# The attention weights of a message group move from SBUF to PSUM in a two-layer graph network

**Profiler page.** One profiled execution on the slowest core, in us unless ns is written; L12 is line 12 of the kernel. 1 busy time (PEld: TensorE's weight loads), 2 busy tenths in 40 slices (PEclk: granted clock), 3 DMA queues, 4 the chain that ended last, 5 costly groups with the idle time before them and its releaser, 6 DMA issues.

```text
span 1727.6 us, 28342 instructions
## 1 busy us (share of the span) xinstructions
PE 1330.0 (77%) x8020; PEld 822.1 (48%) x8020; DVE 1249.4 (72%) x2952; ACT 547.5 (32%) x1572; POOL 1252.6 (73%) x1277
## 2 busy tenths in 40 slices
PE   4266778777888888654798888788888888788886
PEld 3122333333333333333566666566656666566665
DVE  7578899898989898765775666566565666666563
ACT  3478333333311111222432322333223322333221
POOL 3377777777777777773777777777777777777774
PEclk8677798989989899755898999899998999999998
DMA  3333233333333233331332223322233222332221
GB/s 107 74 71 70 70 74 73 73 75 72 73 71 76 72 75 74 74 76 41 81 80 75 71 73 78 84 75 71 73 82 80 76 73 73 84 78 74 72 75 48
DMA packets 144216, 128.17 MB, mean 74 GB/s; under 512 B 54323, under 2 KB 122675, under 8 KB 144052
## 3 DMA queue, kind: packets, MB, share of 16 engines
q0 software_dynamic: 40192, 86.90, 20.7%
q1 hardware_dynamic: 103428, 39.31, 8.8%
q10 hardware_dynamic: 432, 0.07, 0.0%
HBM read 120.92 MB, written 5.22 MB: 73 GB/s over the span
## 4 chain that ended last, share of the span: by engine, by line
POOL 40%; issue 15%; DVE 8%; PE 4%; SPq 2%; DMA 1%; ACT 1%; DVEq 1%; POOLq 0%; ACTq 0%
POOL work L659 40%; DVE big L1133 5%; PE ps L1614 2%; SPq L538 1%; DVE big L1104 1%; SPq L536 1%; DVEq L1096 1%; DMA w_sb<-vtab 1%; PE ps L1577 1%; PE ps L1602 0%; SPq L534 0%; DVE work L1089 0%; ACT ohT L744 0%; PE ps L1584 0%; DVE keep L1078 0%
## 5 line engine op out<-in xcount | busy, mean ns | idle before, releaser
L659 POOL DMA_INDIRECT work<-table,src_i x706 | 686.0, 972 | 239.8 <-issue 215.0
L650 POOL DMA_INDIRECT work<-table,src_i x550 | 550.9, 1002 | 212.1 <-issue 167.4
L1731 PE MATMUL ps<-keep,work 128*128 128x384 bf16 x2525 | 454.9, 331 | 2.2 <-DVE work L1369 1.4
L1744 PE MATMUL ps<-work 128*128 128x128 f32 x1616 | 243.6, 314 | 143.5 <-DMA work<-table,src_i 137.1
L1614 PE MATMUL ps<-big 128*17 128x512 f32 x800 | 282.6, 671 | 66.4 <-DVE big L1133 61.9
L1731 PEld LDWEIGHTS ps<-keep,work 128*128 128x128 bf16 x2525 | 251.9, 103 | 148.9 <-issue 7.9
L1744 PEld LDWEIGHTS ps<-work 128*128 128x128 f32 x1616 | 228.8, 225 | 170.2 <-issue 168.2
L1133 DVE SCALAR_TENSOR_TENSOR big<-ps,big 128x512 f32<-128x512 f32 x400 | 272.3, 739 | 2.6 <-PE ps L1602 1.1
L1390 DVE TENSOR_TENSOR big<-big,ps 128x128 f32 x404 | 116.5, 288 | 203.1 <-PE ps L1744 161.8
L881 ACT ACTIVATE ohT<-typ_f,row_f 128x128 f32<-128x128 int32 x202 | 70.1, 394 | 399.1 <-PE ps L1719 382.6
L1369 DVE TENSOR_TENSOR work<-selfs,proj 128x640 bf16<-128x640 int16 x250 | 116.8, 488 | 50.4 <-PE ps L1731 45.2
(11 more groups left out here) (185 smaller groups left out, 1345.6 us busy)
## 6 DMA issues: line engine op xcount, KB each, us to landing
work<-table,src_i POOLq DMA_INDIRECT x1256
typ_f<-typ_r SPq DMA_DIRECT2D x202, 64.0 KB
dstb<-dst_r SPq DMA_DIRECT2D x138, 64.0 KB
w_sb<-vtab SPq DMA_DIRECT2D x552, 1.0 KB
dstb<-src_r SPq DMA_DIRECT2D x101, 64.0 KB
table<-big SPq DMA_DIRECT2D x5, 360.0 KB, 3.8
out<-work SPq DMA_DIRECT2D x25, 64.0 KB
table<-keep SPq DMA_DIRECT2D x23, 64.0 KB
```

The source lines that it names most:

```text
L650: nc.gpsimd.indirect_dma_start(out=g0[:, gi % SL, t, :], out_offset=None, in_=table0, in_offset=bass.IndirectOffsetOnAxis(ap=src_i[:, tile ...
L659: nc.gpsimd.indirect_dma_start(out=g1[:, s, t, :], out_offset=None, in_=table1, in_offset=bass.IndirectOffsetOnAxis(ap=src_i[:, gi * G + t ...
L1731: last = mm(cols((6 + s % 2) * 512, 3 * D), ohx[:, c % OHS, j, :], split[:, b].rearrange("p k c -> p (k c)"), start=(b == 0), stop=(b == N ...
L1744: last = mm(cols((2 + s % 2) * 512 + t // S1 * B * W1, B * W1), g1[:, s, t, :], sel1[:, s % 2, t].rearrange("p b w -> p (b w)"), start=(t ...
```

**Old kernel.**

| | us |
|---|---|
| median of 3 runs | 1733.47 (1731.04 to 1737.03) |
| the profiled execution's own time | 1729.32 |
| its span in the profile | 1727.6 |
| VectorE busy in the span | 1249.4 (72%) |
| TensorE matmuls busy | 1330.0 (77%) |
| GpSimd busy | 1252.6 (73%) |

**Task.**

```python
def _L0_gnn_ref(x, edge_index, W, att_src, att_dst, bias):
    h = (x @ W).reshape(n, H, C)                       # H = 8, C = 16
    a_src = jnp.einsum('nhc,hc->nh', h, att_src)
    a_dst = jnp.einsum('nhc,hc->nh', h, att_dst)
    e = jax.nn.leaky_relu(a_src[src] + a_dst[dst], NEG_SLOPE)
    m = jax.ops.segment_max(e, dst, num_segments=n)
    ex = jnp.exp(e - m[dst])
    denom = jax.ops.segment_sum(ex, dst, num_segments=n)
    msg = h[src] * (ex / denom[dst])[:, :, None]
    return jax.ops.segment_sum(msg, dst, num_segments=n).reshape(n, H * C) + bias
...
h = jnp.maximum(_layernorm(x, axis=-1), 0.0)
x = x + _L0_gnn_ref(h, edge_index, ...)
h = jnp.maximum(_layernorm(x, axis=-1), 0.0)
x = x + _L1_gnn_ref(h, src, dst, edge_type_32, edge_weight1, ...)
```

**Patch.** The weights `pt` leave SBUF and lie in PSUM, in bank 0 behind the 64 columns of `ade`. The maximum writes them there and the multiply reads them from there, with the same shapes and types. `scores0` of a group now waits until the multiply of the group before is done (`s_msg`), where it waited for the maximum (`s_v0`).

```diff
-        pt = sb("pt", [P, G, H])
...
         ade = bank(0, G * H)
+        pt = bank(0, G * H, G * H).rearrange("p (t h) -> p t h", t=G)
...
                 dve.wait_ge(s_ade, gi + 1)
                 dve.wait_ge(got0[s], gathered0(gi))
-                nc.vector.tensor_tensor(out=pt[:], in0=g0[:, s, :, ROWF:ROW0],
+                nc.vector.tensor_tensor(out=pt, in0=g0[:, s, :, ROWF:ROW0],
                                         in1=ade.rearrange("p (t h) -> p t h", t=G), op=ALU.max).then_inc(s_v0, 1)
                 dve.wait_ge(s_v0, gi + 1)
                 nc.vector.tensor_tensor(
                     out=msg[:, s % 2].rearrange("p t (h c) -> p t h c", h=H),
                     in0=g0[:, s, :, 0:ROWF].rearrange("p t (h c) -> p t h c", h=H),
-                    in1=pt[:].unsqueeze(3).to_broadcast([P, G, H, HF]), op=ALU.mult).then_inc(s_msg, 1)
+                    in1=pt.unsqueeze(3).to_broadcast([P, G, H, HF]), op=ALU.mult).then_inc(s_msg, 1)
...
                 if gi:
-                    pe.wait_ge(s_v0, gi)
+                    pe.wait_ge(s_msg, gi)
```

**Estimate beforehand.** VectorE was taken to bound the dense work, small transfers and ScalarE the layer's last hundred microseconds. Terms summed to about zero, plus or minus 3 us, on a 3-run median, giving 1733.5 us, between 1727 and 1741.

**After the run.** About level: a run takes 0.31% more time than it did.

| | before | after |
|---|---|---|
| median, 17 runs each | 1732.10 us | 1735.67 us |
| lowest and highest | 1727.45 to 1737.03 | 1732.14 to 1745.35 |
| ratio to before | | 1.0031 (95% interval 1.0021 to 1.0041) |
| profiled execution, its span | 1729.32, 1727.6 us | 1734.50, 1732.8 us |

By the ratio the kernel became 5.4 us slower (1732.1 x 0.0031). The kernel before is told here by 17 runs, of which the table ahead of the prediction had three.

The account below looks back on a forecast made before the run.

Parts of the forecast that it names:

- no change: Whole kernel: time stays within 0.3% of before; chance 0.65.
- slower by over 0.3%: Whole kernel: time grows by more than 0.3%; chance 0.19.
- the sum: Whole kernel: effects of multiply, maximum and later scores add to about zero, plus or minus 3 us.
- The multiply: VectorE's message multiply, 69 times: one input in PSUM changes each by at most about 10 ns, under 1 us in all.
- The maximum: VectorE's maximum, 208 ns, now writing to PSUM: no row to cost it; 30 ns either way would be 2 us.
- The wait in the dense turns: Scores in turns with dense work: they already start behind the multiply, as TensorE is busy until then; nothing added.
- The wait behind the dense work: Scores after the dense work: each slips about 1.3 us into 3 us of slack before ScalarE's next one-hot; 1 us put on it.
- the strongest way to slower: Nine or so turns behind the dense work: the 1.3 us slip comes on the path, 12 us, giving 1745 us.
- whatever the multiply gains or loses, 69 times, shows nearly whole: While dense work is left: VectorE, busy eight or nine tenths, sets the pace, so multiply changes reach the kernel's time.

**Why the forecast held and its reasoning did not.**

The prediction gave 1733.5 us with a range of 1727 to 1741 and no change as the likeliest case. The change measured 1735.7 us, inside the range, and 1.0031 of before (1.0021 to 1.0041), some 5.4 us slower. Taken at its word 1.0031 falls just into the case "slower by over 0.3%", which had a chance of 0.19; its interval reaches into "no change". That the number came out only 2.2 us from the forecast is partly luck: the sum was "about zero, plus or minus 3 us", the change cost 5.4, and the forecast started from a median of 3 runs that was 1.4 us above that of 17.

**The main cause.** With its weights in PSUM, the message multiply takes as long as before but no longer holds up GpSimd's gathers. VectorE's one-hots for the dense counts (line 1110, 128x500, 256 of them) pay for it. A one-hot in which a gather ends lasts until 0.11 us behind that end, where it takes some 340 ns otherwise. A held-up gather always ended 0.82 us behind the multiply, and so 0.3 us into a one-hot, which then took 418 ns; of the freed gathers 51 end 0.35 to 0.44 us into one, which then takes 466 to 555. The one-hots grew from 76.0 to 80.5 us busy (358 to 376 ns each) and in a second trace of the change to 79.6, on the engine that sets the pace. Ten traces side by side, with the 36 turns that hold the one-hots timed from the first to the 37th multiply:

| kernel | mean of a one-hot, ns | of 256: 400 to 450 ns, over 450 | first to 37th multiply, us |
|---|---|---|---|
| before, two traces | 358, 358 | 41, 8; 40, 9 | 386.2, 387.1 |
| the later wait alone, two traces | 357, 357 | 42, 6; 38, 8 | 383.1, 386.5 |
| the whole change, two traces | 376, 373 | 2, 51; 3, 44 | 389.2, 390.6 |
| the change, some gathers held back longer | 374 | 2, 49 | 388.4 |
| weights in another bank, wait as before | 372 | 4, 41 | 398.8, with new waits of its own |
| before, without most gathers | 350 | 2, 7 | 383.4 |
| the change, without most gathers | 350 | 3, 5 | 383.2 |

The one-hots grow with the operand in PSUM and not with the wait, and only where the gathers run. Over these turns the change took 4.2 us more than the mean of the four traces with the weights in SBUF and all gathers, and, with most gathers left out of both kernels, 0.2 us less with the change than without it. What is argued and not shown is why the freed gathers end as late in a one-hot as they do: the one run that tried to move them away from the one-hots hardly moved them.

**The multiply.** The prediction compared 1.19 ns a column with and without an input in PSUM and expected at most 10 ns of difference. It measured 1287 against 1292 ns: right, and worth 0.3 us.

**The maximum.** It had no row for writing to PSUM, and gave 30 ns either way. It measured 219 against 208 ns, 0.8 us over 69 groups.

**The wait in the dense turns.** The prediction had the scores start behind the multiply there already, with nothing to add. The first 57 turns with the wait alone took 603.8 and 606.6 us, against 604.9 and 607.0 without any change: right.

**The wait behind the dense work.** The prediction let each scores step slip by 1.3 us, put 1 us on it because the next one-hot had slack, and named 12 us as the strongest way to slower. The slip is there. Timeline of the kernel after, in the turn from which the prediction took its 3 us: ScalarE's one-hot now waits for the scores and starts 0.1 us behind them, no longer for a transfer:

```profile
744.19 1.03 PE L1566 MATMUL ps<-w_sb,ohT 128*128 128x32 f32 x4 [5.82 <-DVE work L1089]
...
745.32 0.69 ACT L744 ACTIVATE ohT<-dstb,big 128x128 f32<-128x128 int32 x2 [6.51 <-PE ps L1566]
```

So the slack is gone here, and four turns grew by 1.1 to 1.4 us each. But a later turn, in which VectorE had idled for TensorE's sums, gave most of it back. The row of that turn before, and after:

```profile
781.97 0.94 DVE L1104 TENSOR_TENSOR big<-big,ps 128x32 f32 x4 [6.61 <-PE ps L1585]
```

```profile
786.13 0.94 DVE L1104 TENSOR_TENSOR big<-big,ps 128x32 f32 x4 [3.04 <-PE ps L1585]
```

From the 58th to the last multiply, the four traces whose scores waited for the maximum here took 107.4, 108.3, 105.7 and 107.4 us, and the six that waited for the multiply 107.6, 108.8, 109.4, 109.2, 109.3 and 108.4 us. The means differ by 1.6 us (108.8 - 107.2), near the 1 us of the sum and far from the 12. With the wait alone the kernel timed 1.0008 (0.9998 to 1.0019) and 1.0026 (1.0008 to 1.0044) of before, which, weighted by their widths, is about 1.0013, or 2.2 us (some 0.6 to 3.8): it agrees with 1.6 us (0.0009) and is no sharper.

**The step that failed** is the sum: "whatever the multiply gains or loses, 69 times, shows nearly whole", and then only the multiply's own duration was priced. What it does to GpSimd had no term, though the trace before showed it: the gathers' longest was 2056 ns at a median of 947, and 58 of the 73 that took over 1.0 us had started inside this multiply. In its place the runs showed the one-hots 3.6 to 4.5 us longer, the largest term of all. As measured the terms are 3.6 to 4.5 us for the one-hots, 0.8 for the maximum, -0.3 for the multiply and 1.6 for the wait: 5.7 to 6.6 us, beside 5.4 (3.6 to 7.1 by the interval) and 6.1 (3.3 to 8.8) measured.

What stays open is the wait's full share. One dense turn (from the 46th to the 47th multiply) took 18.4 us or more in all six traces with the later wait and 16.2, 18.4, 16.2 and 13.5 us in the four without; if the wait makes the longer turn more likely, up to some 2 us belong to it that the sum above doesn't hold. The kernel before alone spans 10 us between its runs.

**What to carry to other kernels.**

When an operand moves between SBUF and PSUM, price the other engine too: look in the trace for gathers that are stretched while the instruction runs, and ask where they go once they are not. Holding an engine up also sets the moments at which its work ends, and freeing it moves them; what they then meet can cost the pacing engine more than the changed instruction itself ever could. Where a difference is 0.3% and a single execution varies by as much, compare groups and stretches between traces, and run the unchanged kernel again before a step in one turn is given a cause.

**What the runs showed of the hardware.**

A multiply of 128x1088 f32 with both inputs in SBUF held up the gathers that started in its first 1.05 us: all 58 ended 0.81 or 0.82 us behind its end, and took 1.06 to 2.06 us instead of 0.94. Gathers that had started before the multiply and ran into it were not held (63 of them, mean 0.946 us). With one input in PSUM all but one of 54 that started inside kept their 0.94 to 0.95 us, at nearly the same duration of the multiply (1292 and 1287 ns). A gather in turn lengthened a bf16 one-hot of 500 columns only if it ended more than 0.25 us into it: the one-hot then ended 0.11 us behind the gather, at 418 ns for an end 0.3 us into it and 466 to 555 ns for one at 0.35 to 0.44 us, against some 340 ns.

Turns of the dense stretch differ between the two traces of the unchanged kernel by steps of 1.0 to 1.3 us, and one by 2.2. Where this turn, from the 46th to the 47th multiply, took 2.2 us more, TensorE's granted clock stood at 0.50 for longer. Stretches of the kernel before (first trace: start and end, us, then busy of each engine, granted clock, DMA share, GB/s):

```profile
565.00:570.00 5.00, 4.24 (x24) 1.21 (x20) 2.81 (x5) 0.59 (x2) 3.78 (x5) 0.51 0.26 60
570.00:575.00 5.00, 3.50 (x24) 1.52 (x24) 1.60 (x8) 1.38 (x4) 3.78 (x5) 1.00 0.30 75
```

and the same turn after:

```profile
568.00:573.00 5.00, 4.24 (x24) 1.34 (x20) 2.61 (x4) 0.72 (x2) 3.78 (x5) 0.50 0.25 59
573.00:578.00 5.00, 5.00 (x21) 2.54 (x23) 0.19 (x1) 1.25 (x4) 3.54 (x4) 0.50 0.30 73
```

Both fell to the lower of the two levels, 1.2 GHz, and before TensorE was back at 2.4 GHz for the sums of this turn where after it was not; VectorE waited for them 4.98 us in one and 7.18 in the other. The second trace of the unchanged kernel has the longer turn too, so the change isn't needed for it; whether the later wait makes it more frequent stays open.
